# Attention stages of a two-layer decoder: keys masked to one head of a strip, weights normalised before they are turned, multiplications on GpSimd

## The chip, the cores and the metric

One NeuronCore of a Trainium2 chip runs the whole program. The metric is device time in microseconds (us) of one execution. Five engines take part: PE (TensorE, with PEld for its weight loads), DVE (VectorE), ACT (ScalarE), POOL (GpSimd) and SP, which starts transfers.

## What is computed

The reference takes 32 sequences of 128 tokens with 128 features and runs two decoder layers. Each has a self-attention with 16 heads, a cross-attention to a context of 128 tokens, and a mixture of experts:

```python
x = x + L0_attn(layernorm(x))               # 16 heads of 8, a learned bias on the scores
x = x + L0_xattn(layernorm(x), ctx)         # softmax over the queries
x = x + L0_ffn(layernorm(x))                # 8 experts, 2 per token
x = x + layernorm(L1_attn(layernorm(x)))    # 16 query heads of 64, one head of keys and values, causal
x = x + L1_xattn(layernorm(x), ctx)         # 16 heads of 8, only the 12 largest scores of a query count
x = x + L1_ffn(layernorm(x))                # 64 experts, 4 per token
```

A head's attention is `softmax(q k^T) v`; in L1_xattn every weight whose score is below the twelfth largest of its row is dropped before the softmax.

## The kernel before

The program is a sequence of stages, each a function: `layer0_attention` (both attentions of layer 0, from about 45 to 512 us of the span), layer 0's routing and experts (to 968), `layer1_self_attention` (to 1525), `layer1_cross_attention` (to 2150) and `layer1_experts` (to the end). The change touches the three attention functions.

In each of them 32 sequences pass through a chain of steps, four at a time (SL = 4 slots, each with two PSUM banks of 128x512). A step belongs to one engine and handles one sequence, or one group g of four heads of it. `timetable` (L105) is given the steps in order, each with a planned length and the steps that it follows, and a PERIOD, the planned distance between two sequences; it places each step at the first free time of its engine, modulo the period, and `run` (L151) writes every engine's queue in that order. At run time nothing but the order is left of the plan: an engine takes its queue in order, and semaphores make it wait for what it needs. So the real period is that of the slowest loop through queues and waits, whatever PERIOD says.

The steps of `layer0_attention` that matter here: `norm`, `power`, `centre` (layer norm; the power runs on POOL, L361), `turn` (transpose), `project` (q and k), `high` and `low` (q and k as a float16 value and a float16 rest), `spread` (PE, 16 products with 0/1 matrices `pick_*`, L575, then two copies on ACT, L486 and L488: each head's 8 features, high and low parts, come to stand in 32 rows), `value`, and for each group g `scores` (two products that add the bias, L597, and four products of 32 rows, L601), `row_max` (DVE, L429), `exps` (ACT, four instructions, L498). Then `turn_weights` (PE, L614) and `weights` (ACT, L504) transpose the exponentials; `weigh` (L622) multiplies them with the values and a column of ones, which gives the row sums; `heads`, `turn_heads`, `divide`, `turn_out`, `out_turned` bring the result back, divide it by the sums and transpose it; `project_out` and `add1` (L445) end the self-attention. The cross-attention's steps (`turn_ctx`, `ctx_keys`, `ctx_scores` with `col_max`, L450, `ctx_weigh` and so on) stand in the same timetable.

`layer1_self_attention` does the same with float32 scores of 64 rows (L1355, after a mask product L1351), float32 `weigh` (L1378), `divide` per group (L1259, L1261), eight transposes `turn_out` (L1385) and `project_out` (L1393). Its four layer norms per sequence include two of an earlier result (`gain_and_add`).

`layer1_cross_attention` finds the 12 largest scores per row on DVE: `top8` (L1577), then `rest` (L1583 negates the maximum for the exponent's bias, L1586 strikes the eight out), `next8` (L1594), `above` (L1601, a 0/1 mask); `exps` run on ACT (L1662), and POOL's `keep` (L1523) multiplies mask and exponentials. L1617 adds the result to x.

## Time and profile before

| | |
|---|---|
| median of 3 runs | 2622.08 us (2621.29 to 2625.05) |
| the profiled execution | 2621.88 us, its span 2620.1 us |
| PE busy | 1994.3 us (76%) |
| DVE busy | 1654.3 us (63%) |
| ACT busy | 1443.4 us (55%) |
| POOL busy | 575.7 us (22%) |
| mean granted TensorE clock | 0.822 of full speed |

The span runs from the first instruction to the last. Busy shares are means over stages that differ: in `layer1_cross_attention` DVE has the most to do, in the other two attention stages PE. So the profile is read by stage, and in a stage by sequence.

### The profile page before, as it was taken

Reading aid. Unit: us, or ns where it says so; the run is one execution under the profiler, and the core shown is the slowest. Engines: PE = TensorE matmul, PEld = TensorE weight load, DVE = VectorE, ACT = ScalarE, POOL = GpSimd, SP = SyncE. Lnnn points to the kernel's source line nnn. Section 1 sums busy time; section 2 is a strip of 40 time slices with the busy share of each in tenths; the row PEclk is TensorE's granted clock in tenths of the full one; section 3 lists DMA queues with packets and bytes.
Section 4 is the critical chain, followed back from the end, with each engine's and each line's share of the span. In section 5 each row is a group of like instructions: output and inputs, shape, how many; then the busy total and the mean of one; then the engine's idle time right before and its main releaser. Section 6 shows DMA issues by size and latency. Waiting matters only on the chain. (4 is left out here: it accounts for less than half of the span.)

```text
span 2620.1 us, 53062 instructions
## 1 busy us (share of the span) xinstructions
PE 1994.3 (76%) x17102; PEld 1519.9 (58%) x17103; DVE 1654.3 (63%) x5862; ACT 1443.4 (55%) x3660; POOL 575.7 (22%) x670
## 2 busy tenths in 40 slices
PE   4898889678999969999999946676776754377630
PEld 3565556465676758888888834454554442265520
DVE  1444444444777755666666649999999977355652
ACT  1777777416998964555555526666666642333310
POOL 1000000001101001111111112222222226753446
PEclk8999999857999988999999966656666655688875
DMA  4000000060000000000000000000000002554432
GB/s 92 6 5 5 4 5 5 1 257 25 18 10 18 2 25 1 1 0 0 0 0 0 0 12 5 4 5 4 5 5 4 2 20 88 161 185 154 149 119 60
DMA packets 92361, 95.52 MB, mean 36 GB/s; under 512 B 24338, under 2 KB 68546, under 8 KB 90178
## 3 DMA queue, kind: packets, MB, share of 16 engines
q1 hardware_dynamic: 84034, 77.09, 9.4%
q0 software_dynamic: 8192, 16.79, 2.0%
q8 instruction: 65, 1.06, 0.2%
q14 instruction: 70, 0.57, 0.1%
HBM read 49.79 MB, written 44.06 MB: 36 GB/s over the span
## 5 line engine op out<-in xcount | busy, mean ns | idle before, releaser
L950 DVE TENSOR_TENSOR f_hidden_low<-f_hidden,f_hidden_high 128x512 f16<-128x512 f32 x256 | 185.7, 731 | 106.3 <-ACT f_hidden_high L1067 105.5
L1297 ACT ACTIVATE s_ex<-s_bank,s_nmx 128x128 f32<-128x128 f32 x512 | 145.9, 368 | 160.9 <-DVE s_nmx L1252 160.9
L1523 POOL TENSOR_TENSOR c_sc<-c_over,c_ex 128x512 f32<-128x512 bf16 x128 | 148.7, 1162 | 376.6 <-DVE c_over L1601 319.0
L1662 ACT ACTIVATE c_ex<-c_sc,c_nmx 128x128 f32<-128x128 f32 x512 | 163.5, 391 | 66.0 <-POOL c_sc L1523 44.5
L1063 ACT ACTIVATE f_hidden<-f_up,f_b 128x512 f32<-128x512 f32 x256 | 174.7, 683 | 20.2 <-PE f_up L1020 20.1
L429 DVE TENSOR_REDUCE nmx<-bank 128x4 f32<-128x512 f32 x128 | 88.5, 691 | 154.2 <-PE bank L601 154.0
L1191 POOL TENSOR_TENSOR s_rstd<-s_mom,s_neghalf 128x1 f32<-128x1 f32 x128 | 70.2, 549 | 490.4 <-DVE s_mom L179 490.4
L498 ACT ACTIVATE eh<-bank,nmx 128x128 f32<-128x128 f32 x512 | 147.2, 381 | 55.3 <-DVE nmx L429 55.3
L1032 PE MATMUL f_down<-f_w_high,f_hidden_high 128*128 128x128 f16 x1024 | 174.8, 219 | 1.2 <-DVE f_hidden_low L950 1.2
L1032 PE MATMUL f_down<-f_w_low,f_hidden_high 128*128 128x128 f16 x1024 | 174.8, 219 | 0.0
L1032 PE MATMUL f_down<-f_w_high,f_hidden_low 128*128 128x128 f16 x1024 | 174.8, 219 | 0.0
L1067 ACT CAST f_hidden_high<-f_hidden 128x512 f16<-128x512 f32 x256 | 158.2, 618 | 8.1
L1940 POOL DMA_INDIRECT e_yg<-slots_out,e_address x128 | 122.6, 957 | 144.0 <-DMA slots_out<-e_yo 73.0
L1749 PE MATMUL c_bank<-c_ident,c_sc 128*128 128x128 f32 x512 | 121.0, 381 | 41.4 <-POOL c_sc L1523 40.5
L1355 PE MATMUL s_bank<-s_kt,s_qt 64*128 64x128 f32 x1024 | 151.6, 289 | 0.0
L1355 PEld LDWEIGHTS s_bank<-s_kt,s_qt 64*128 64x128 f32 x1024 | 126.7, 191 | 34.2 <-issue 34.2
L1930 POOL DMA_INDIRECT slots_in<-e_xn,e_address x128 | 126.4, 987 | 53.1 <-issue 38.7
L1586 DVE MATCH_REPLACE8 c_rest<-c_top,c_sc 128x128 f32<-128x128 f32 x512 | 135.0, 272 | 0.0
L361 POOL TENSOR_TENSOR rstd<-mom,neghalf 128x1 f32<-128x1 f32 x64 | 35.1, 549 | 426.3 <-DVE mom L411 426.3
L1378 PE MATMUL s_bank<-s_va,s_pt 128*128 128x65 f32 x1024 | 128.2, 274 | 0.3 <-ACT s_pt L1303 0.3
L1378 PEld LDWEIGHTS s_bank<-s_va,s_pt 128*128 128x128 f32 x1024 | 123.5, 193 | 4.4 <-ACT s_pt L1303 0.6
L1749 PEld LDWEIGHTS c_bank<-c_ident,c_sc 128*128 128x128 f32 x512 | 84.0, 196 | 65.8 <-issue 64.9
(375 smaller groups left out, 5725.1 us busy)
## 6 DMA issues: line engine op xcount, KB each, us to landing
slots_in<-r_zeros SPq DMA_DIRECT2D x16, 1024.0 KB
e_xg<-slots_in SPq DMA_DIRECT2D x64, 256.0 KB, 2.9
slots_out<-e_yo SPq DMA_DIRECT2D x64, 256.0 KB
f_w<-in_L_ffn_W SPq DMA_DIRECT2D x16, 256.0 KB, 3.0
e_staged<-in_L_ffn_keys SPq DMA_DIRECT2D x16, 256.0 KB, 3.7
e_staged<-in_L_ffn_values SPq DMA_DIRECT2D x16, 256.0 KB, 3.9
xres<-in_x SPq DMA_DIRECT2D x4, 512.0 KB, 6.2
cx<-in_ctx SPq DMA_DIRECT2D x32, 64.0 KB, 1.8
```

Source lines behind the costliest of these rows:

```text
L498: m = act.activation(eh[:, s, h * P:(h + 1) * P], bank[s][g % 2][:, h % HG * P:(h % HG + 1) * P], ACT.Exp, bias=nmx[:, s, h:h + 1])
L950: eng.tensor_tensor(hidden_parts[1][:, n % RING, c, :], hidden[:, n % RING, c, :], hidden_parts[0][:, n % RING, c, :], ALU.subtract).then_ ...
L1032: m = pe.matmul(down[n % DOWN][:, k * P:(k + 1) * P], hidden_parts[x][:, n % RING, c, k * P:(k + 1) * P], w2_parts[w][:, n // GROUPS, c * ...
L1063: act.activation(hidden[:, n % RING, c, :], up[j % UP][:, :], func, bias=b1[:, s, c:c + 1] if b1_dram is not None else 0.0).then_inc(hidde ...
L1067: act.copy(hidden_parts[0][:, n % RING, c, :], hidden[:, n % RING, c, :]).then_inc(hidden_high, 1)
L1297: m = act.activation(ex[:, s, h * P:(h + 1) * P], bank[s][g % 2][:, h % HG * P:(h % HG + 1) * P], ACT.Exp, bias=nmx[:, s, h:h + 1])
L1355: m = pe.matmul(out[:, j * P:(j + 1) * P], qt[r, s, HG * (g % 2) + j, :], kt[r, s, :], start=False, stop=True, skip_group_check=True, tile ...
L1378: m = pe.matmul(bank[s][g % 2][:, j * (D + 1):(j + 1) * (D + 1)], pt[:, s, h * P:(h + 1) * P], va[:, s, :], start=True, stop=True)
L1523: pool.tensor_tensor(sc[:, s, g * 512:(g + 1) * 512].rearrange("p (h k) -> p h k", h=HG), over[:, s, :, :], ex[:, s, :].rearrange("p (h k) ...
L1586: m = dve.match_replace(rest[:, s, h % HG, :], top[:, s, h, :], sc[:, s, h * P:(h + 1) * P], -3.0e38)
L1662: m = act.activation(ex[:, s, h % HG * P:(h % HG + 1) * P], sc[:, s, h * P:(h + 1) * P], ACT.Exp, bias=nmx[:, s, h:h + 1])
L1749: m = pe.transpose(bank[s][g % 2][:, j * P:(j + 1) * P], sc[:, s, h * P:(h + 1) * P], ident[:, :])
```

## The change

**Scores.** The keys' float16 parts `kh` and `kl` are multiplied on POOL by a 0/1 mask `owner` into `khm` and `klm` [128, 4 heads, 128 keys]: in the copy for head j of a strip of 32 rows only that head's 8 rows are left. One product of 32 rows by 512 columns then gives four heads' scores. Three of them (qh·khm, qh·klm, ql·khm) make a group, and two groups are computed as a pair, in turns on two row strips and into the two banks. `spread` on PE and ACT, `value` as a step of its own and the `pick_*` matrices go. `layer1_self_attention` splits q and k into float16 parts in the same way (`queries_high`, `queries_low`, `keys_low`) and runs its scores in pairs on two strips of 64 rows, without a mask by head.

**Weights.** In layer 0 and in the self-attention of layer 1, DVE sums each row of the exponentials (`total`, a reduction of 128x512 and a reciprocal, per group), POOL multiplies the exponentials by it in place (`scale`, 128x512), and only then are they transposed. `weigh` then gives the result in the transposed form that `project_out` takes, so `heads`, `turn_heads`, `divide` and `turn_out` go from `layer0_attention`, `divide` and `turn_out` from `layer1_self_attention`, where ACT's `heads` copies the result. The cross-attention of layer 1 keeps these steps.

**The rest.** `gain_and_add` has two instructions instead of four, and POOL adds a row to x ahead of it (`shift`, twice a sequence, 128x128). In `layer1_cross_attention` the negation of the maximum moves from DVE to POOL (`negate`). Planned lengths change, and with them the order of all queues; PERIOD goes from 14.5 to 17, from 16 to 17 and from 19 to 21.

The core of the diff, `layer0_attention` first:

```diff
-    PERIOD = 14.5
-    COPIES = {"qh": (0, 1), "ql": (2, 3), "kh": (0, 2), "kl": (1, 3)}
+    PERIOD = 17.0
...
-             ("pe", "value", 0.25, [("act", "spread")]),
-             ("act", "value", 0.2, [("pe", "value")])] +
+            [("pe", "project", 0.9, [("act", ("turned", 0))]),
+             ("act", "high", 0.9, [("pe", "project")]),
+             ("dve", "low", 0.6, [("act", "high")]),
+             ("pool", ("spread", 0), 1.1, [("act", "high")]),
+             ("pool", ("spread", 1), 1.1, [("dve", "low")])] +
+            [task for pair in range(2) for task in (
+                ("pe", ("scores", pair), 1.9, [("pool", ("spread", 1))] if pair == 0 else [("act", ("exps", 1))]),
+                ("dve", ("row_max", 2 * pair), 0.7, [("pe", ("scores", pair))]),
+                ("dve", ("row_max", 2 * pair + 1), 0.7, [("pe", ("scores", pair))]),
+                ("act", ("exps", 2 * pair), 1.5, [("dve", ("row_max", 2 * pair))]),
+                ("act", ("exps", 2 * pair + 1), 1.5, [("dve", ("row_max", 2 * pair + 1))]))] +
             [task for g in range(NG) for task in (
-                ("pe", ("scores", g), 0.7, [("act", "spread")] if g == 0 else [("act", "value")] if g == 1 else
-                 [("act", ("exps", g - 2))]),
-                ("dve", ("row_max", g), 0.65, [("pe", ("scores", g))]),
-                ("act", ("exps", g), 1.1, [("dve", ("row_max", g))]))] +
+                ("dve", ("total", g), 0.9, [("act", ("exps", g))]),
+                ("pool", ("scale", g), 1.1, [("dve", ("total", g))]))] +
             [task for g in range(NG) for task in (
-                ("pe", ("turn_weights", g), 0.5,
-                 [("act", ("exps", g)), ("act", ("exps", g + 2) if g < 2 else ("weights", g - 2))]),
-                ("act", ("weights", g), 0.5, [("pe", ("turn_weights", g))]))] +
-            [("pe", ("weigh", g), 0.45, [("act", ("weights", NG - 1))]) for g in range(NG)] +
-            [("act", "heads", 0.5, [("pe", ("weigh", g)) for g in range(NG)]),
...
+            def spread(s, i, n):
+                if n == 0:
+                    pool.wait_ge(t.high.sem[s], t.high.at(i, 0))
+                else:
+                    pool.wait_ge(t.low.sem[s], t.low.at(i))
+                k, masked = ((kh, khm), (kl, klm))[n]
+                pool.tensor_tensor(masked[:, s, :, :], k[:, s, :].unsqueeze(1).to_broadcast([P, HG, P]),
+                                   owner[:, :].unsqueeze(2).to_broadcast([P, HG, P]), ALU.mult
+                                   ).then_inc(t.masked.sem[s], 1)
+
+            def scale(s, i, g):
+                pool.wait_ge(t.rcp.sem[s], t.rcp.at(i, g))
+                e = eh[:, s, g * HG * P:(g + 1) * HG * P].rearrange("p (h k) -> p h k", h=HG)
+                pool.tensor_tensor(e, e, rcp[:, s, g * HG:(g + 1) * HG].unsqueeze(2).to_broadcast([P, HG, P]),
+                                   ALU.mult).then_inc(t.p.sem[s], 1)
...
+            def total_and_reciprocal(s, i, g):
+                dve.wait_ge(t.eh.sem[s], t.eh.at(i, g))
+                heads = slice(g * HG, (g + 1) * HG)
+                steps.mark(dve.tensor_reduce(total[:, s, heads],
+                                             eh[:, s, g * HG * P:(g + 1) * HG * P].rearrange("p (h k) -> p h k", h=HG),
+                                             AX_X, ALU.add))
                 steps.after()
+                dve.reciprocal(rcp[:, s, heads], total[:, s, heads]).then_inc(t.rcp.sem[s], 1)
...
+            def scores(s, i, pair):
+                if pair == 0:
+                    pe.wait_ge(t.masked.sem[s], t.masked.at(i, 1))
+                else:
+                    pe.wait_ge(t.eh.sem[s], t.eh.at(i, 1))
+                pe.sem_inc(tgate, 1)
+                for b in range(2):
+                    g = 2 * pair + b
+                    for part in range(2):
+                        pe.matmul(bank[s][b][:, :], flip16[:, :], bias[:, part, g * 512:(g + 1) * 512],
+                                  start=part == 0, stop=False, skip_group_check=True)
+                for n, (q, k) in enumerate(((qh, khm), (qh, klm), (ql, khm))):
+                    for b in range(2):
+                        g = 2 * pair + b
+                        r = slice(32 * g, 32 * g + 32)
+                        m = pe.matmul(bank[s][b][:, :], q[r, s, :], k[r, s, :, :].rearrange("p h k -> p (h k)"),
+                                      start=False, stop=n == 2, skip_group_check=True, tile_position=(32 * g, 0))
+                        if n == 2:
+                            m.then_inc(t.sh_ps.sem[s], 1)
...
+            def weigh(s, i):
+                pe.wait_ge(t.pt.sem[s], t.pt.at(i, NG - 1))
                 for j in range(HG):
...
```

`layer1_self_attention`:

```diff
+            def shift(s, i, n):
+                if n:
+                    pool.wait_ge(t.x_normed.sem[s], t.x_normed.at(i))
+                pool.sem_inc(pgate, 1)
+                x = xres[:, i * SL + s, :]
+                pool.tensor_tensor(x, x, rows[:, 2 * n + 1, :], ALU.add).then_inc(t.shifted.sem[s], 1)
...
+            def scores(s, i, pair):
+
+                if pair == 0:
+                    pe.wait_ge(t.kl.sem[s], t.kl.at(i))
                 else:
-                    pe.wait_ge(t.e.sem[s], t.e.at(i, g - 2))
+                    pe.wait_ge(t.e.sem[s], t.e.at(i, 1))
                 pe.sem_inc(tgate, 1)
+                for b in range(2):
+                    pe.matmul(bank[s][b][:, :], identb[:, :], mask[:, :, :].rearrange("p h k -> p (h k)"),
+                              start=True, stop=False, skip_group_check=True)
                 for j in range(HG):
...
```
```python
                    for n, (q, k) in enumerate(((qth, kth), (qth, ktl), (qtl, kth))):
                        for b in range(2):
                            r = slice(D * b, D * b + D)
                            m = pe.matmul(bank[s][b][:, j * P:(j + 1) * P], q[r, s, HG * pair + j, :], k[r, s, :],
```

`layer1_cross_attention`:

```diff
+                ("dve", ("top8", g), 1.15, [("act", ("scores", g))]),
+                ("pool", ("negate", g), 0.25, [("dve", ("top8", g))]),
+                ("dve", ("rest", g), 1.40, [("dve", ("top8", g))] + ([("dve", ("next8", g - 1))] if g else [])),
+                ("act", ("exps", g), 1.6, [("pool", ("negate", g))] + ([("pool", ("keep", g - 1))] if g else [])),
+                ("dve", ("next8", g), 1.15, [("dve", ("rest", g))]),
                 ("dve", ("above", g), 0.75, [("dve", ("next8", g))] + ([("pool", ("keep", g - 1))] if g else [])),
...
+            def negate(s, i, g):
+
+                pool.wait_ge(t.top8.sem[s], t.top8.at(i, g))
+                pool.tensor_tensor(nmx[:, s, g * HG:(g + 1) * HG], top[:, s, g * HG:(g + 1) * HG, 0],
+                                   minus[:, :].to_broadcast([P, HG]), ALU.mult).then_inc(t.nmx.sem[s], 1)
...
                 dve.wait_ge(t.top8.sem[s], t.top8.at(i, g))
-                dve.tensor_scalar(nmx[:, s, g * HG:(g + 1) * HG], top[:, s, g * HG:(g + 1) * HG, 0], -1.0, None,
-                                  ALU.mult).then_inc(t.nmx.sem[s], 1)
+                dve.wait_ge(t.next8.sem[s], t.next8.at(i, g - 1))
+                dve.sem_inc(vgate, 1)
```

How the queues move, at three places. PE in `layer0_attention`, steady state, before: one sequence's four groups of scores (bank10 and bank11 are the two banks of its slot), with the steps of other slots between them (`kl`, `xt` and so on are operands by name; bank01 and bank3x belong to other sequences).

```order
L582 MATMUL bank11<-wv,xt 128x128
L597 MATMUL bank10<-bias,flip16 128x512 x2
L601 MATMUL bank10<-ks,qs 128x128 x4
L656 MATMUL bank30<-xt,gk 128x128
L661 MATMUL bank31<-wvo,ct 128x128
L597 MATMUL bank11<-bias,flip16 128x512 x2
L601 MATMUL bank11<-ks,qs 128x128 x4
L622 MATMUL bank01<-pt,va 32x128 x4
L597 MATMUL bank10<-bias,flip16 128x512 x2
L601 MATMUL bank10<-ks,qs 128x128 x4
L597 MATMUL bank11<-bias,flip16 128x512 x2
L601 MATMUL bank11<-ks,qs 128x128 x4
```

Now:

```order
L598 MATMUL bank01<-ident,eh 128x128 x4
L559 MATMUL bank30<-ident,xn 128x128
L606 MATMUL bank01<-pt,va 32x128 x16
L578 MATMUL bank10<-bias,flip16 128x512 x2
L578 MATMUL bank11<-bias,flip16 128x512 x2
L584 MATMUL bank10<-khm,qh 128x512
L584 MATMUL bank11<-khm,qh 128x512
L584 MATMUL bank10<-klm,qh 128x512
L584 MATMUL bank11<-klm,qh 128x512
L584 MATMUL bank10<-khm,ql 128x512
L584 MATMUL bank11<-khm,ql 128x512
L630 MATMUL bank30<-xt,gk 128x128
```

The two groups of a pair now come together, with no other sequence's step between them, and the second pair is the last of the period.

POOL in `layer0_attention`, in the loop over turns, as a difference: the last rows of before (`power` alone), and of now the first period of a turn up to `scale` of group 3.

```order
-L361 TENSOR_TENSOR rstd<-mom,neghalf 128x1 x3
+L357 TENSOR_TENSOR rstd<-mom,neghalf 128x1
+L371 ISA
+L373 TENSOR_TENSOR eh<-eh,rcp 128x512
+L366 TENSOR_TENSOR khm<-kh,owner 128x512
+L356 ISA
+L357 TENSOR_TENSOR rstd<-mom,neghalf 128x1
+L364 REGISTER_ALU
+L366 TENSOR_TENSOR klm<-kl,owner 128x512
+L371 REGISTER_ALU
+L373 TENSOR_TENSOR eh<-eh,rcp 128x512
```

Per sequence there were two `power` (rstd). Now there come, in this order: the youngest sequence's first `power`, `scale` of group 2 of the sequence one slot older (eh), the youngest's first `spread` (khm), a `power` of a sequence two slots older, the second `spread` (klm), `scale` of group 3 of the older sequence, and behind these rows the youngest's own groups 0 and 1.

DVE in `layer1_self_attention`, in the loop, before: two groups' `row_max` (s1_nmx) and `divide` (s1_rcp, s1_ao) around a `centre` (s1_xn) and a `norm` of other slots.

```order
L1252 TENSOR_REDUCE s1_nmx<-s1_bank10 128x4
L1224 TENSOR_SCALAR s1_xn<-s1_xn,s1_mom,s1_rstd 128x128
L1252 TENSOR_REDUCE s1_nmx<-s1_bank11 128x4
L1259 RECIPROCAL s1_rcp<-s1_bank00 128x4
L92 REGISTER_ALU
L1261 TENSOR_TENSOR s1_ao<-s1_bank00,s1_rcp 128x256
L174 BN_STATS s1_stat<-s1_bank30 128x6
L92 REGISTER_ALU
L177 BN_AGGR s1_mom<-s1_stat 128x2
L92 REGISTER_ALU
L179 TENSOR_SCALAR s1_mom<-s1_mom 128x1
L1259 RECIPROCAL s1_rcp<-s1_bank01 128x4
```

Now, the same place: the `centre` stands between two `row_max`, and each `total` with its reciprocal right behind the exponentials that it sums.

```order
L1250 TENSOR_REDUCE s1_nmx<-s1_bank30 128x4
L1217 REGISTER_ALU
L1220 TENSOR_SCALAR s1_xn<-s1_xn,s1_mom,s1_rstd 128x128
L1249 REGISTER_ALU
L1250 TENSOR_REDUCE s1_nmx<-s1_bank31 128x4
L1257 TENSOR_REDUCE s1_total<-s1_ex 128x4
L92 REGISTER_ALU
L1261 RECIPROCAL s1_rcp<-s1_total 128x4
L174 BN_STATS s1_stat<-s1_bank10 128x6
L92 REGISTER_ALU
L177 BN_AGGR s1_mom<-s1_stat 128x2
L92 REGISTER_ALU
```

The products of PSUM and reciprocal have left DVE, and the reductions over s1_ex, which lies in SBUF, have come.

## Rows read from the trace of the kernel before

**Rows 1.** Page, part 2: the span in 40 slices, granted clock in tenths
```profile
PEclk8999999857999988999999966656666655688875
```

**Rows 2.** Windows: each engine's busy us (instructions), granted clock, DMA share, GB/s
```profile
300.00:360.00 60.00, 54.06 (x526) 35.71 (x524) 27.28 (x91) 43.84 (x140) 4.94 (x9) 1.00 0.02 6
...
1180.00:1260.00 80.00, 79.15 (x634) 70.56 (x633) 54.93 (x178) 40.12 (x121) 10.97 (x20) 1.00 0.00 0
...
1720.00:1800.00 80.00, 56.03 (x432) 38.74 (x431) 73.70 (x357) 53.55 (x144) 22.50 (x22) 0.63 0.01 4
...
2260.00:2620.00 360.00, 186.89 (x1792) 148.41 (x1792) 173.28 (x336) 94.12 (x160) 186.16 (x194) 0.78 0.43 135
```

**Rows 3.** One line each, once per sequence: ns min/median/max, first and last start, three stretches
```profile
L450 DVE TENSOR_REDUCE nmax<-bank x8: 278/280/281, 251.0 to 349.1; 128x1 f32<-128x128 f32 x8
...
L1281 ACT ACTIVATE s_xt<-s_bank,s_bin,s_gin x4: 475/476/477, 1195.4 to 1244.4; 128x128 f32<-128x128 f32 x4
...
L1617 DVE TENSOR_TENSOR xres<-xres,c_bank x6: 278/278/281, 1703.9 to 1795.0; 128x128 f32 x6
```

**Rows 4.** Timeline of PE in layer0_attention: start us, us, what, [idle before]
```profile
308.88 0.59 PE L597 MATMUL bank<-bias,flip 128*128 128x512 f16 x2 [0.98 <-ACT eh L498]
309.40 0.39 PE L601 MATMUL bank<-ks,qs 32*128 32x128 f16 x4
309.73 0.66 PE L630 MATMUL bank<-ident,ot 128*128 128x128 f32 x4
```

**Rows 5.** Timeline of PE in layer1_cross_attention, two row strips
```profile
1701.27 0.22 PE L1736 MATMUL c_bank<-c_ks,c_qs 32*128 32x128 f16 x1
1701.28 0.22 PE L1692 MATMUL c_bank<-c_bias,c_onesb 3*128 3x128 bf16 x1
```

**Rows 6.** Timelines of DVE and ACT in layer0_attention
```profile
304.48 0.69 DVE L429 TENSOR_REDUCE nmx<-bank 128x4 f32<-128x512 f32 x1 [2.41 <-PE bank L601]
...
308.55 0.28 DVE L406 BATCH_NORM_STATS2 stat<-xres 128x6 f32 x1
...
309.19 0.15 DVE L411 TENSOR_SCALAR mom<-mom 128x1 f32<-128x1 f32 x1
...
307.59 1.15 ACT L498 ACTIVATE eh<-bank,nmx 128x128 f32<-128x128 f32 x4
...
311.57 0.60 ACT L504 COPY pt<-bank 128x512 f32<-128x512 f32 x1
...
312.04 0.30 ACT L476 COPY xt<-bank 128x128 f32<-128x128 f32 x1
```

**Rows 7.** Prices on POOL: one line's durations, page part 5, lines of layer0's experts
```profile
L1523 POOL TENSOR_TENSOR c_sc<-c_over,c_ex x128: 1155/1162/1168, 1557.6 to 2133.3; 128x512 f32<-128x512 bf16 x128
...
L361 POOL TENSOR_TENSOR rstd<-mom,neghalf 128x1 f32<-128x1 f32 x64 | 35.1, 549 | 426.3 <-DVE mom L411 426.3
...
L990 POOL TENSOR_TENSOR f_w_low<-f_w,f_w_high 128x512 f16<-128x512 f32 x8 | 10.6, 1322 | 0.6
...
L987 POOL CAST f_w_high<-f_w 128x512 f16<-128x512 f32 x8 | 6.0, 756 | 325.1 <-DVE acc L1084 244.0 <-DMA f_w<-in_L_ffn_W 81.1
```

**Rows 8.** Timelines of DVE and POOL in layer1_cross_attention, then L1583 in all and in a window
```profile
1813.40 1.15 DVE L1583 TENSOR_SCALAR c_nmx<-c_top 128x4 f32<-128x4 f32 x1
...
1813.36 1.16 POOL L1523 TENSOR_TENSOR c_sc<-c_over,c_ex 128x512 f32<-128x512 bf16 x1 [3.42 <-DVE c_over L1601]
...
L1583 DVE TENSOR_SCALAR c_nmx<-c_top x128: 156/170/1158, 1554.0 to 2129.5; 128x4 f32<-128x4 f32 x128
...
L1583 DVE TENSOR_SCALAR c_nmx<-c_top 128x4 f32<-128x4 f32 x17 | 7.6, 449 | 0.1
```

**Rows 9.** Timeline of PE in layer1_self_attention
```profile
1241.15 0.38 PE L1351 MATMUL s_bank<-s_mask,s_identb 128*128 128x512 bf16 x1
...
1241.46 1.16 PE L1355 MATMUL s_bank<-s_kt,s_qt 64*128 64x128 f32 x8
...
1242.55 0.39 PE L1351 MATMUL s_bank<-s_mask,s_identb 128*128 128x512 bf16 x1
```

More of the change, by code:

```diff
@@ L1170, in layer1_self_attention @@
+                ("act", ("weights", g), 0.6, [("pe", ("turn_weights", g))]))] +
+            [task for pair in range(2) for task in (
+                ("pe", ("weigh", pair), 1.0, [("act", ("weights", pair + 2))]),
+                ("act", ("heads", pair), 0.6, [("pe", ("weigh", pair))]))] +
+            [("pe", "project_out", 2.1, [("act", ("heads", 1))])] +
+            normed(3, [("pe", "project_out")], "gain_and_add", 0.85), PERIOD, LATENCY, SL)
         block = ctx.enter_context(nc.Block())
```

528 lines of the change are left out of this document (222 added, 306 removed).

## The prediction, made before the changed kernel had run

> **What bounds the kernel now.** The page's slices first: the TensorE clock is full in both self-attention stages and drops in the layer 1 cross-attention and the experts [rows 1], so prices taken from one stage don't hold in another. Then the windows by stage [rows 2]. In 300:360 (layer 0) PE is busy 54.06 of 60 us, in 1180:1260 (self-attention of layer 1) 79.15 of 80, both at clock 1.00; in 1720:1800 (cross-attention) DVE is busy 73.70 of 80 and the clock is 0.63. So PE sets the first two stages and DVE the third. Third, what a sequence costs, from an instruction that occurs once per sequence [rows 3]: (349.1-251.0)/7 = 14.0 us, (1244.4-1195.4)/3 = 16.3 us and (1795.0-1703.9)/5 = 18.2 us. There are 32 sequences a stage; I count a change of the period 30 times, since the ends overlap less.
>
> The change takes load off PE and puts it on POOL and DVE. Load off the bound is worth nothing if a new loop through the queues is longer, so I add up, per stage, the loop that the new orders make.
>
> **layer0_attention: about 16.0 us instead of 14.0.** The loop runs: second pair of scores, exponentials of group 2, `total`, POOL's `scale` of group 2, both `spread`, first pair of the next sequence, exponentials of 0 and 1, and the second pair again, because `exps` of group 1 releases it.
> - A pair of scores: two bias products take 309.40-308.88 = 0.52 us [rows 4], so 0.26 each. Four of these are 1.04. The six new products have the same 512 columns; if the two strips run together that is three times 0.26, in all 1.82. With the hand-over of ACT to PE (exponentials end at 307.59+1.15 = 308.74, PE starts at 308.88) and a little for that of PE to DVE it is 2.0 [rows 4, 6].
> - `row_max` 0.69 [rows 6], after 0.3 in which the `norm` ahead of it is held by `scale` (see below).
> - DVE then has to pass `row_max` of group 3, a `centre`, two additions or maxima of 128 columns (0.28 each [rows 3]) and a `norm` (308.55 to 309.34, 0.79 [rows 6]) before `total` of group 2: 0.69+0.35+0.57+0.79 = 2.4, more than the exponentials of group 2 (1.15). `total` itself: 0.69 as the maximum of the same shape, and 0.2 for the reciprocal of four columns (L1583 takes 0.16 on as many when nothing holds it [rows 8]), 0.9.
> - POOL: `scale`, `spread`, `power`, `spread`. A multiplication of 128x512 takes 1.16 there, with 0.01 of spread over 128, and a power 0.55 [rows 7]: 3x1.16+0.55 = 4.0, and 0.1 to get there.
> - Scores 2.0, `row_max` 0.69, `exps` 1.15, `weights` 0.60 and `turned` 0.30 that stand in ACT's queue between groups 0 and 1, `exps` 1.15 [rows 6]: 5.9.
>
> Sum 2.0+0.3+0.7+2.4+0.9+4.1+5.9 = 16.3; instructions that follow at once on an engine start about 0.1 before the end of the one ahead, so 16.0. PE's own work in it is some 11 us, so it is no longer the bound. **+2.0x30 = +60 us.** Bounds: below, POOL's masks at the price of a cast, 0.76 [rows 7], nothing held and ACT's order harmless, 14.6 (+18); above, POOL at 1.32 [rows 7] and strips one after the other, 2x0.78 more, 18.0 (+120). I take 1.16, the row nearest in form (two inputs, 512 columns, float32 out). What went from PE and ACT here (16 products and two copies of `spread`, `heads`, `turn_heads`, `divide`, `turn_out`) lay beside this loop and is worth nothing.
>
> The Trainium skill (GPSIMD Engine Reference, Engine selection) speaks against the move: elementwise work on two inputs is given to VectorE, GpSimd being about twice as slow. The rows say 1.16 against 0.69; by the page's factor, an estimate, it would be 1.38 and the three in the loop 0.7 more, +20 us.
>
> **The hold.** At 1813.36 POOL starts a 1.16 us product; DVE's negation of 4 columns starts at 1813.40 and takes 1.15, where it takes 0.156 at best [rows 8]. So some DVE instructions between SBUF and SBUF stand still while POOL multiplies. Among these I count the last small step of `norm`, `centre` and the second half of `gain_and_add`, but no reduction.
>
> **layer1_self_attention: about 15.3 us instead of 16.3.** PE loses: a group of scores takes 1242.55-1241.15 = 1.40 [rows 9], four 5.6. Now a pair is two masks (0.31 each) and 24 products of 128 columns, each 0.08 (309.40 to 309.73 for four [rows 4]), 1.6 with strips together, 2.5 without: 3.2 to 5.0. Transposes and narrow products go too. PE then needs at most 15, and DVE's queue sets the loop: four `norm` 3.2, four `row_max` 2.8, four `total` 3.6, `queries_low` 2x0.69, two `gain_and_add` 1.4, two `centre` 0.7, `keys_low` 0.3: 13.3 us. POOL now multiplies 4x1.16 a sequence right beside it: `centre` of norm 2 stands between the two `row_max` while `scale` of group 3 runs, the end of `norm` 3 and of `gain_and_add` beside `scale` of 0 and 1, `centre` of norm 1 beside 2: 0.3 to 0.8 each, 2.0 in all. **-1.0x30 = -30 us.** Bounds: nothing held, 13.3 (-90); all four held for a whole 1.16 and no overlap, 17.9, but PE's old 16.3 is nearer to where a queue with slack settles (0).
>
> **layer1_cross_attention: about 17.9 us instead of 18.2.** DVE's 73.70 us are 16.8 a sequence; L1583 is 7.6/17 for each of four groups [rows 8], 1.8 that goes. 15.0 are left. But a loop goes through other engines: `low` releases `spread` on POOL, behind it stand `keep` of group 2 and the negation of group 3, which `exps` of group 3 waits for, which stands ahead of the copy of the next scores on ACT, which `top8` waits for. DVE from `top8` to `low` is the 15.0 less a quarter of its group work and the division, 3.1, and 0.8 for what the longer POOL work holds: 12.7. Then 2x1.16, the negation (between 0.16 on DVE and 0.55 for POOL's power: 0.4), exponentials 1.27 at this stage's pace and a copy 0.6, six hand-overs 0.5: 17.8 to 18.0. **-0.3x30 = -9 us.** Bounds: the same loop with a negation of 0.16 and nothing held, 16.8 (-42); POOL at 1.32 and holds doubled, 19.0 (+24).
>
> **Ends.** The chain of one sequence gets longer in layer 0 (sums and POOL where PE was), shorter in the self-attention, and setup loses a dozen small DVE instructions: between -8 and +8, taken as nothing.
>
> Sum: 60-30-9 = +21 us on the profiled execution's 2621.88, which is 0.2 below the median of the runs. Forecast **2643 us**. About 0.2%, 5.2 us, is what a measurement here tells from no change.
>
> **Rivals.**
> 1. *Faster: DVE isn't held, and POOL's masks are cheap.* If what I call held is only the form of L1583, the self-attention falls to 13.3 to 14 (-70 to -90), the cross-attention to about 17 (-36), and layer 0, with masks at 0.76 and no hold, to 14.7 (+21): about -95, 2527 us; with half of it 2580. It decides from holds below 1.0 us a sequence in the self-attention together with a layer 0 loop below 15.2. For it: no reduction or MAX8 was ever held. Against: every one of the four kinds of instruction that I count reads SBUF and writes SBUF, like L1583. Chance 0.28.
> 2. *Slower still: the strips take turns.* Products of 32 rows started 0.01 apart on two strips once [rows 5], but there one had 3 rows. If they run one after the other, layer 0 gains 2x0.78, the self-attention waits some 0.7 longer for `keys_values` behind `weigh`: +68, 2711 us. Chance 0.14. By the Trainium skill (TensorEngine Tiling (Array Packing), Key Properties) different tiles multiply in parallel, so by that page this rival falls; no row here shows two like products doing so.
> 3. *Slower: the clock.* The granted clock is 1.00 in the two windows in which PE works almost without a gap, and 0.63 and 0.78 in the two in which it often waits [rows 2]. In layer 0 PE will wait over 1 us several times a period. If the lower level is granted for a part of the stage, say a mean of 0.85, the 4 us of PE in the loop become 4.7: +21, and the self-attention loses its gain in part: 2675 us. Against: the clock was full in layer 0 with single waits of 0.98 [rows 4]. Chance 0.16.
> 4. *The forecast's own case*, with the bounds partly offsetting: 0.42, from 2605 to 2675.
>
> Faster by over 0.2%: rival 1 and a little of 4, 0.30. Within 0.2%: from 4 (and halves of 1), 0.10. Slower: 0.60. For 8 in 10 the range takes half of rival 1 and most of 2: 2575 to 2700.
>
> **What would show it.** In layer 0: one L450 per 15 to 16.5 us, PE busy near 70%, POOL over 50%, waits of PE for POOL's klm and of POOL for the reciprocal. In the self-attention: a period of 14.8 to 15.8, DVE over 90% busy with `centre` and `gain_and_add` far above 0.35 at their longest. In the cross-attention: a period within 0.5 of before, DVE less busy than 92%. I am wrong if layer 0's period is 14.5 or less, if DVE's small instructions keep their shortest times beside `scale`, or if PE is still busy over 95% in the self-attention.

## The result, and the profile after

The changed kernel takes 2656.72 us (median of 3 runs, 2650.86 to 2659.86) against 2622.08: 1.012 times as long, 95% interval 1.009 to 1.015. The forecast was 2643, range 2575 to 2700. That is the right side and near the size, but the parts show that it came out right by errors that offset each other, which is luck.

The page of the changed kernel, part 2 (the span in 40 slices: POOL's busy share and the granted clock, in tenths):

```profile
POOL 1444444431101010354455424344444435763446
PEclk8779777875699999699999965556655655598875
```

POOL has something to do in all three attention stages, and in the first nine slices, `layer0_attention`, the clock that stood at 9 and 8 [rows 1] now shows 7s as well. The same stage in one long window, before and then after (busy us and instructions of PE, PEld, DVE, ACT, POOL; granted clock, DMA share, GB/s):

```profile
100.00:500.00 400.00, 358.49 (x3345) 237.34 (x3342) 184.12 (x597) 290.16 (x937) 30.71 (x56) 0.99 0.02 5
```

```profile
100.00:500.00 400.00, 323.65 (x2182) 186.26 (x2183) 233.50 (x635) 196.57 (x703) 169.47 (x191) 0.79 0.01 4
```

PE is busy for less, 323.65 us for 358.49, though its clock fell from 0.99 to 0.79. What a sequence costs is read as in [rows 3], now over all 32 of a stage: one instruction each that occurs once per sequence, its first and last start. Before:

```profile
L450 DVE TENSOR_REDUCE nmax<-bank x32: 278/280/292, 83.2 to 508.1; 128x1 f32<-128x128 f32 x32
...
L174 DVE BATCH_NORM_STATS2 s_stat<-acc x32: 282/294/295, 976.9 to 1477.9; 128x6 f32 x28, 128x6 f32<-128x128 f32 x4
...
L1617 DVE TENSOR_TENSOR xres<-xres,c_bank x32: 277/280/288, 1592.7 to 2142.1; 128x128 f32 x28, 128x128 f32<-128x128 f32 x4
```

After:

```profile
L461 DVE TENSOR_REDUCE nmax<-bank x32: 283/284/292, 96.2 to 599.5; 128x1 f32<-128x128 f32 x32
...
L174 DVE BATCH_NORM_STATS2 s_stat<-acc x32: 276/280/285, 1068.4 to 1507.0; 128x6 f32 x28, 128x6 f32<-128x128 f32 x4
...
L1621 DVE TENSOR_TENSOR xres<-xres,c_bank x32: 280/281/289, 1615.7 to 2179.6; 128x128 f32 x28, 128x128 f32<-128x128 f32 x4
```

The same three after the change, for 20 intervals in the middle of each stage:

```profile
L461 DVE TENSOR_REDUCE nmax<-bank x21: 283/283/286, 167.0 to 501.3; 128x1 f32<-128x128 f32 x21
...
L174 DVE BATCH_NORM_STATS2 s_stat<-acc x21: 276/279/284, 1124.0 to 1407.7; 128x6 f32 x21
...
L1621 DVE TENSOR_TENSOR xres<-xres,c_bank x21: 280/280/283, 1689.8 to 2070.1; 128x128 f32 x21
```

| | before | after | difference |
|---|---|---|---|
| layer 0 attention, a sequence: (last - first)/31 | 13.71 us | 16.24 us | +2.53 |
| the same in the middle of the stage | 14.0 us [rows 3] | 16.7 us | +2.7 |
| start of the first of these | 83.2 | 96.2 | +13 |
| start of the last of these | 508.1 | 599.5 | +91 |
| first `norm` of the self-attention | 976.9 | 1068.4 | +92 |
| self-attention, a sequence | 16.16 us | 14.15 us | -2.01 |
| the same in the middle of the stage | 16.3 us [rows 3] | 14.2 us | -2.1 |
| first result of the cross-attention | 1592.7 | 1615.7 | +23 |
| cross-attention, a sequence | 17.72 us | 18.19 us | +0.47 |
| the same in the middle of the stage | 18.2 us [rows 3] | 19.0 us | +0.8 |
| last result of the cross-attention | 2142.1 | 2179.6 | +38 |
| end of the span | 2620.1 | 2654.9 | +35 |

So layer 0 loses 91 us (13 of them until its first sequence is through), the self-attention gives back 68, the cross-attention loses 15. The forecast had +60, -30 and -9. In layer 0 and in the cross-attention the last two or three intervals of a stage are short (10.66 and 4.58 us at the end of layer 0), since no younger sequence stands in the queues any more, so (last - first)/31 lies below the period. The forecast's periods, 16.0, 15.3 and 17.9 us, are to be held against the middle of the stages: 16.7, 14.2 and 19.0.

POOL's new prices, over all their executions (ns min/median/max):

```profile
L366 POOL TENSOR_TENSOR khm<-kh,owner x32: 1038/1040/1042, 51.3 to 572.2; 128x512 f16<-128x512 f16 x32
...
L373 POOL TENSOR_TENSOR eh<-eh,rcp x128: 1038/1039/1044, 60.0 to 587.7; 128x512 f32<-128x512 f32 x128
```

A mask or a scaling takes 1.04 us, not the 1.16 of `keep` [rows 7] that I had taken. And what POOL holds of DVE:

```profile
L1220 DVE TENSOR_SCALAR s_xn<-xres,s_mom,s_rstd x32: 345/346/1044, 1072.5 to 1511.7; 128x128 f32 x28, 128x128 f32<-128x128 f32 x4
L1220 DVE TENSOR_SCALAR s_xn<-s_xn,s_mom,s_rstd x32: 346/707/710, 1074.6 to 1514.3; 128x128 f32<-128x128 f32 x32
...
L422 DVE TENSOR_SCALAR mom<-mom x64: 153/153/155, 43.6 to 595.8; 128x1 f32<-128x1 f32 x64
```

`centre` of the third norm, which stands beside `scale`, takes 0.707 us in the middle and 0.346 at best; of the second norm's 7 of 32 are held. In the kernel before, without `scale` beside them, all 64 took 0.335 to 0.345 us. The last step of `norm` (L422, one column) is never held: 153 to 155 ns, and 153 to 156 in the self-attention. DVE's timeline of the self-attention, the ends of one sequence's round (start, us, what):

```profile
1221.72 0.82 DVE L1232 SCALAR_TENSOR_TENSOR xres<-s_y,s_rstd,xres 128x128 f32 x1
1222.47 1.28 DVE L1240 TENSOR_TENSOR s_qtl<-s_bank,s_qth 128x512 f16<-128x512 f32 x2
...
1230.94 0.71 DVE L1220 TENSOR_SCALAR s_xn<-s_xn,s_mom,s_rstd 128x128 f32<-128x128 f32 x1
...
1235.42 0.85 DVE L1232 SCALAR_TENSOR_TENSOR xres<-s_y,s_rstd,xres 128x128 f32 x1
1236.19 1.27 DVE L1240 TENSOR_TENSOR s_qtl<-s_bank,s_qth 128x512 f16<-128x512 f32 x2
```

From L1240 to L1240 it is 1236.19-1222.47 = 13.7 us, in which no gap is longer than 0.21 us (many are 0.15, ahead of an instruction that needs the result of the one before it). Held are the second half of one of the two `gain_and_add` (0.82 and 0.85; the other one, at 1226.05, took 0.35) and that `centre` (0.71): 0.5 and 0.4, 0.9 a sequence.

### The profile page after: what moved, and what is told of

It is laid out like the page before. It is cut to its first block and busy times, and to the rows that moved or that the text cites. A ratio compares the mean times of both kernels' runs of the same rounds, so it can differ in the third digit from the quotient of the medians.

```text
span 2654.9 us, 49878 instructions
## 1 busy us (share of the span) xinstructions
PE 1886.9 (71%) x15150; PEld 1262.3 (48%) x15151; DVE 1746.0 (66%) x5810; ACT 1381.9 (52%) x3564; POOL 1023.8 (39%) x1245
## 5 line engine op out<-in xcount | busy, mean ns | idle before, releaser
L373 POOL TENSOR_TENSOR eh<-eh,rcp 128x512 f32<-128x512 f32 x128 | 133.0, 1039 | 308.0 <-DVE rcp L451 308.0
L1656 ACT ACTIVATE c_ex<-c_sc,c_nmx 128x128 f32<-128x128 f32 x512 | 163.5, 390 | 154.0 <-POOL c_nmx L1522 153.9
L1186 POOL TENSOR_TENSOR s_ex<-s_ex,s_rcp 128x512 f32<-128x512 f32 x128 | 135.2, 1056 | 84.2 <-DVE s_rcp L1261 83.6
L1728 PE MATMUL c_bank<-c_ident,c_sc 128*128 128x128 f32 x512 | 134.4, 415 | 46.4 <-POOL c_sc L1529 45.7
L508 ACT COPY pt<-bank 128x512 f32<-128x512 f32 x128 | 77.5, 610 | 153.3 <-PE bank L598 153.0
L440 DVE TENSOR_REDUCE nmx<-bank 128x4 f32<-128x512 f32 x128 | 82.5, 686 | 107.9 <-PE bank L584 107.9
L1728 PEld LDWEIGHTS c_bank<-c_ident,c_sc 128*128 128x128 f32 x512 | 93.3, 214 | 90.1 <-issue 77.2
L961 POOL CAST f_w_high<-f_w 128x512 f16<-128x512 f32 x8 | 6.0, 755 | 324.5 <-DVE acc L1058 244.0
L578 PE MATMUL bank<-bias,flip 128*128 128x512 f16 x256 | 88.7, 483 | 59.7 <-POOL klm L366 32.9
```

Source lines behind the costliest of these rows:

```text
L1656: m = act.activation(ex[:, s, h % HG * P:(h % HG + 1) * P], sc[:, s, h * P:(h + 1) * P], ACT.Exp, bias=nmx[:, s, h:h + 1])
L1728: m = pe.transpose(bank[s][g % 2][:, j * P:(j + 1) * P], sc[:, s, h * P:(h + 1) * P], ident[:, :])
```

## The experiments

Theories. *Loop*: each stage's period is the sum of a loop through the queues as the prediction describes it. *Clock*: in layer 0 the loss is TensorE's lower clock, and the loop alone is shorter. For the other stages: *hold* (POOL's work stops DVE) against *queues* (DVE's and PE's work alone).

### One stage changed at a time

Three kernels, each with one of the three functions changed and the other two as before (the edit is that function's part of the diff).

> Only layer0_attention is the changed one, the other stages are those of before. If the stages add up as the traces say (one sequence per 16.24 us on average instead of 13.71, times 31 intervals), 78 us are lost: 2700 us, with the stage's clock at 0.8 to 0.85 as in the changed kernel. If the low clock of that stage came from its neighbours or from the changed program as a whole, the loss would be nearer to the 60 us of the forecast's loop: 2680.

Measured 2723.24 us, 1.038 times before (1.0356 to 1.0405).

> Only layer1_self_attention is the changed one. By the traces a sequence takes 14.15 us instead of 16.16, times 31: 62 us less, 2560 us, faster than both kernels. If its gain in the changed kernel is only the shift of a boundary to the next stage, less than 30 us come: above 2592.

Measured 2549.16 us, 0.9703 (0.9678 to 0.9729).

> Only layer1_cross_attention is the changed one. By the traces 18.19 us a sequence instead of 17.72, times 31: 15 us more, 2637 us. By the forecast's loop 9 us less: 2613.

Measured 2635.59 us, 1.0055 (1.0028 to 1.0082).

Layer 0 alone costs 101 us, more than the 78 expected: its period in that run was (608.4-95.3)/31 = 16.55, and with 12 us of a later start the trace has 100 of it. The self-attention alone saves 73, the cross-attention alone costs 14. The three add up to +42; together they measured +35. The low clock of layer 0 belongs to that stage, not to its neighbours: with them as before it is 0.77 in 100:500, a little below the 0.8 to 0.85 expected. And the self-attention's part of the change is by itself a faster kernel than both.

### Layer 0: clock or loop

More work for PE, in the changed kernel, into columns of the slot's bank that nothing reads:

```diff
                 if pair == 0:
+                    pe.wait_ge(t.low.sem[s], t.low.at(i))
+                    for n in range(8):
+                        pe.matmul(bank[s][1][:, 2 * P:4 * P], flip16[:, :], bias[:, 0, 0:2 * P],
+                                  start=True, stop=True, skip_group_check=True)
                     pe.wait_ge(t.masked.sem[s], t.masked.at(i, 1))
```

> The changed kernel with eight more products of 256 columns per sequence in layer0_attention (into columns that nothing reads), while PE waits for POOL's khm and klm; at full clock they take about 0.9 us, at the low one 1.8. If the clock costs what the slow stretches show, PE's extra work raises the granted clock and the stage gets shorter or stays: 2640 to 2657 us. If the clock is no part of the loss, the stage stays or gets longer by up to 0.8 us a sequence: 2657 to 2680.

Measured 2619.1 us, 0.9991 of before (0.9972 to 1.001): 38 us less than the changed kernel, by adding eight products a sequence, and 21 below the range expected. The control has the wait without the products:

> Control for the run with eight more products in layer0_attention (2619.1): the changed kernel with the same added wait of PE for low, without the products. If those products helped through the clock: as the changed kernel, 2657 us. If the wait (another order of arrival on PE) was what helped: 2620.

Measured 2658.3 us, 1.0133 (1.0094 to 1.0173), as the changed kernel. So it was not the wait. The window 100:500 of the two, with the products and without:

```profile
100.00:500.00 400.00, 323.01 (x2612) 198.64 (x2604) 257.64 (x702) 217.34 (x781) 185.71 (x208) 0.95 0.02 4
```

```profile
100.00:500.00 400.00, 328.04 (x2155) 190.10 (x2159) 230.39 (x626) 194.50 (x698) 166.11 (x186) 0.76 0.01 4
```

The clock is 0.95 with them and 0.76 without; more sequences pass (DVE does 257.64 us of work in the same 400 us instead of 230.39). (Last - first)/31 is (553.2-90.6)/31 = 14.92 us with them and (605.6-95.4)/31 = 16.46 without.

What the low clock does to the loop is seen in the changed kernel itself, in two pairs of scores, 7 us apart (timeline of PE: start, us, what, [idle before, ended by]):

```profile
538.87 1.80 PE L578 MATMUL bank<-bias,flip 128*128 128x512 f16 x4 [1.05 <-POOL klm L366]
540.61 0.60 PE L584 MATMUL bank<-khm,qh 32*128 32x512 f16 x2
541.01 0.63 PE L584 MATMUL bank<-klm,qh 32*128 32x512 f16 x2
...
542.00 0.47 PE L598 MATMUL bank<-ident,eh 128*128 128x128 f32 x1
...
546.12 1.02 PE L578 MATMUL bank<-bias,flip 128*128 128x512 f16 x4 [0.41 <-ACT eh L502]
547.08 0.39 PE L584 MATMUL bank<-khm,qh 32*128 32x512 f16 x2
547.31 0.38 PE L584 MATMUL bank<-klm,qh 32*128 32x512 f16 x2
...
547.83 0.38 PE L630 MATMUL bank<-xt,gk 128*128 128x128 f32 x1
```

Two strips' products run together (a row x2 lasts as long as one product). PE had stood idle for 1.05 us ahead of the first pair, which takes 542.00-538.87 = 3.13 us at a granted clock of 0.52, nearly all of it at the lower level (1.2 GHz). The second takes 547.83-546.12 = 1.71 at 1.00 (2.4 GHz). Two pairs lie on the loop, so it is 2.8 us a period longer where both are slow. Over all pairs that start in 100:500, the rows' lengths come to 4.82 us a period in the changed kernel and 3.75 with the eight products: 1.1 of the 1.2 us by which the products shorten the period in the middle of the stage (16.7 to 15.5).

The loop without the low clock can be read where PE is fast for several periods: in the changed kernel from 471 to 516 us (clock 0.97), with the eight products from 370 to 505 (clock 1.00):

```profile
L461 DVE TENSOR_REDUCE nmax<-bank x4: 283/284/285, 471.4 to 516.3; 128x1 f32<-128x128 f32 x4
```

```profile
L461 DVE TENSOR_REDUCE nmax<-bank x10: 283/283/284, 370.8 to 505.4; 128x1 f32<-128x128 f32 x10
```

That is (516.3-471.4)/3 = 15.0 us and (505.4-370.8)/9 = 15.0 us. So of the changed kernel's 16.7 us, 15.0 are loop and 1.7 are clock. One round of that loop with the eight products, from a first pair of scores by way of the second pair to the next sequence's first pair (PE, then POOL from `scale` of group 2 to klm):

```profile
328.86 1.02 PE L582 MATMUL bank<-bias,flip 128*128 128x512 f16 x4
...
334.23 1.02 PE L582 MATMUL bank<-bias,flip 128*128 128x512 f16 x4 [1.25 <-ACT eh L502]
...
343.77 1.02 PE L582 MATMUL bank<-bias,flip 128*128 128x512 f16 x4
```

```profile
340.07 1.04 POOL L373 TENSOR_TENSOR eh<-eh,rcp 128x512 f32<-128x512 f32 x1 [3.44 <-DVE rcp L451]
...
342.58 1.04 POOL L366 TENSOR_TENSOR klm<-kl,owner 128x512 f16<-128x512 f16 x1
```

First pair to second pair 5.37 us (5.9 in the prediction), second pair to `scale` 5.84 (6.4), `scale` to the next first pair 3.70 (4.0): 14.9 in all, and each link ends in the wait that the prediction named.

What is left of the loop at full clock was tested by its order on POOL: the older sequence's `power` goes behind the second `spread`.

```diff
+            queue = order["pool"]
...
+            for n in [n for n, task in enumerate(queue) if task[0] == "power" and task[3] == 1]:
+                queue[n], queue[n + 1] = queue[n + 1], queue[n]
             run(pool, order["pool"], TURNS, {"power": power, "spread": spread, "scale": scale})
```

> The run with eight more products (2619.1), and in POOL's queue of layer0_attention the power of the older sequence goes behind the second spread instead of ahead of it. If POOL's scale, spread, power, spread lie on the loop that sets the period at full clock, 0.5 us a sequence is saved, 16 us: 2603. If another engine's queue sets it, 2619.

Measured 2606.67 us, 0.996 (0.9935 to 0.9985), 12 us less than with the products alone. POOL's timeline in the new order:

```profile
333.10 1.04 POOL L373 TENSOR_TENSOR eh<-eh,rcp 128x512 f32<-128x512 f32 x1 [3.43 <-DVE rcp L457]
...
335.09 1.04 POOL L366 TENSOR_TENSOR klm<-kl,owner 128x512 f16<-128x512 f16 x1
```

`scale` to the end of klm (L366, second) was 342.58+1.04-340.07 = 3.55 us and is 335.09+1.04-333.10 = 3.03: 0.52 less. (Last - first)/31 fell by 0.41, to (542.1-92.2)/31 = 14.51, but a part of that is the clock, 0.97 in 100:500 instead of 0.95. Where the clock is 1.00, here from 301 to 464 us, the period fell from 15.0 to (463.9-301.8)/11 = 14.7:

```profile
L467 DVE TENSOR_REDUCE nmax<-bank x12: 281/283/283, 301.8 to 463.9; 128x1 f32<-128x128 f32 x12
```

So POOL's queue does lie on the loop, as the prediction said, but of the 0.52 only 0.22 come through (14.96 to 14.74); what sets the period below that was not looked for.

### The strips

In the changed kernel's layer 0 the three products of one group are written before those of the other, so that the two strips no longer alternate in the program:

```diff
-                for n, (q, k) in enumerate(((qh, khm), (qh, klm), (ql, khm))):
-                    for b in range(2):
+                for b in range(2):
+                    for n, (q, k) in enumerate(((qh, khm), (qh, klm), (ql, khm))):
```

> The changed kernel; in layer0_attention the three products of one group come before the three of the other, so the two row strips no longer alternate and the products run one after the other, 0.65 us longer per pair at full clock. If what counts is the loop, the first group is ready as early as now and the second 0.65 later, when the maximum of the first is done: nothing is lost in the loop, and PE has 1.3 us more to do per sequence, which may raise the granted clock as the eight added products did: 2620 to 2657 us. If the running together of the strips is what keeps the loop short: 2690 to 2700.

Measured 2650.32 us, 1.0115 (1.0081 to 1.0148), (594.6-96.3)/31 = 16.07. This is no test of strips one after the other, for PE did not run them so:

```profile
312.33 0.40 PE L584 MATMUL bank<-khm,qh 32*128 32x512 f16 x2
312.55 0.39 PE L584 MATMUL bank<-klm,qh 32*128 32x512 f16 x2
312.77 0.39 PE L584 MATMUL bank<-khm,ql 32*128 32x512 f16 x2
```

Each kind of product still comes twice at a time, the two strips' starts 0.01 us apart, as in the changed kernel: the second strip's first product, written fourth, started with the first strip's first. (So PE is not strictly in the order of its queue where two strips are concerned.) PE had no more to do, 322.43 us in 100:500 for 323.65, and the clock was 0.80 for 0.79. What the running together is worth in layer 0 was not measured.

The same in the self-attention (the loop over b outermost), with the other stages as before:

> The run with only layer1_self_attention changed (2549.2 us); its scores' products go through one strip after the other, 0.66 us longer per pair, 1.3 a sequence. If DVE's queue (86.5 of 100 us busy) sets the stage: 2545 to 2560 us. If PE (82.7 of 100 us) sets it, 1.3 times 31: 2590.

Measured 2560.65 us, 0.9768 (0.9743 to 0.9792), 11 us more than with the strips alternating; the period is (1426.2-980.0)/31 = 14.39 instead of (1421.1-983.1)/31 = 14.13. Here the strips were parted for the most part. The ninth, tenth and last start among one pair's products:

```profile
1154.79 0.22 PE L1376 MATMUL s_bank<-s_kth,s_qtl 64*128 64x128 f16 x1
1154.80 0.26 PE L1376 MATMUL s_bank<-s_kth,s_qth 64*128 64x128 f16 x2
...
1155.42 0.22 PE L1376 MATMUL s_bank<-s_kth,s_qtl 64*128 64x128 f16 x1
```

The first strip's twelve products begin at 1154.33; the second strip joins with the row x2, when three of them are still to come. The pair's products start over 1.09 us, alternating over 0.62 (1155.32 to 1155.94 in the run without this edit). So PE has not the 1.3 us more of the expectation but 0.9 a sequence, and that cost 0.26. In 1140:1220 PE is busy 69.60 of 80 us instead of 64.62, DVE 68.58 instead of 70.25: DVE is the nearer to a bound when they alternate, PE has room, and neither is quite alone.

### Cross-attention: the negation

The stage's change alone, with all queues in the same order, but the negation on DVE behind `top8`:

```diff
                 m.then_inc(t.top8.sem[s], 1)
+                dve.wait_ge(t.top8.sem[s], t.top8.at(i, g))
+                dve.tensor_scalar(nmx[:, s, g * HG:(g + 1) * HG], top[:, s, g * HG:(g + 1) * HG, 0], -1.0, None,
+                                  ALU.mult).then_inc(t.nmx.sem[s], 1)
...
             def negate(s, i, g):
-                pool.wait_ge(t.top8.sem[s], t.top8.at(i, g))
-                pool.tensor_tensor(nmx[:, s, g * HG:(g + 1) * HG], top[:, s, g * HG:(g + 1) * HG, 0],
-                                   minus[:, :].to_broadcast([P, HG]), ALU.mult).then_inc(t.nmx.sem[s], 1)
+                pass
```

> As the run with only layer1_cross_attention changed (2635.6 us), all queues in the same order, but the negation is done by DVE right behind top8 instead of by POOL. If that stage is longer because ACT's exponentials wait for a negation that stands behind keep and spread in POOL's queue (about 154 us of such waits in the changed kernel), it gets shorter although DVE is held for up to 1.1 us in places: 2600 to 2625 us. If the longer loop is that of low, spread and keep whatever the negation does, or if DVE's own work sets it, the time stays or rises by the negation's mean of 0.46 us a group, 1.8 a sequence: 2636 to 2690.

Measured 2672.49 us, 1.0188 (1.0151 to 1.0225): 37 us more than with POOL. So in this queue the negation off DVE is a gain, and by subtraction the stage loses by the rest of its change (masks on POOL, another order); these two were not tried apart. In its new place on DVE it is hardly held (ns min/median/max; compare L1583 in [rows 8], up to 1158):

```profile
L1595 DVE TENSOR_SCALAR c_nmx<-c_top x128: 169/170/535, 1552.0 to 2179.3; 128x4 f32<-128x4 f32 x128
```

Four times 0.17, and four waits for `top8` to end, are about the 1.0 us by which the period grew ((2193.4-1599.5)/31 = 19.16 for 18.15): DVE's queue has no room for them.

With ACT doing it ahead of the exponentials (in short, `act.activation(nmx, top, ACT.Identity, scale=-1.0)`, then a wait for itself):

> The same, but ACT does the negation, just ahead of the exponentials that use it (some 0.2 to 0.3 us of ACT per group; in the stage ACT is busy 60 of 100 us). If POOL's queue holds the negation back: 2590 to 2620, less than with DVE, since nothing is held. If DVE's 83 of 100 us and the loop through low and spread set the stage: 2630 to 2640.

Measured 2638.23 us, 1.006 (1.0038 to 1.0082), no different from POOL. The negation's place in POOL's queue is not the loss either. The loop itself is in the changed kernel's timelines, POOL, ACT and DVE in turn (start, us, what, [idle before, ended by]):

```profile
1770.78 1.03 POOL L1515 TENSOR_TENSOR c_klm<-c_kl,c_owner 128x512 f16<-128x512 f16 x1
1771.78 1.15 POOL L1529 TENSOR_TENSOR c_sc<-c_over,c_ex 128x512 f32<-128x512 bf16 x1
1772.90 0.19 POOL L1522 TENSOR_TENSOR c_nmx<-c_top,c_minus 128x4 f32<-128x4 f32 x1
...
1773.18 1.28 ACT L1656 ACTIVATE c_ex<-c_sc,c_nmx 128x128 f32<-128x128 f32 x4 [1.11 <-POOL c_nmx L1522]
1774.37 1.04 ACT L1649 COPY c_sc<-c_bank 128x512 f32<-128x512 f32 x2
...
1775.07 0.87 DVE L1581 MAX8 c_top<-c_sc 128x8 f32<-128x128 f32 x4 [0.16 <-ACT c_sc L1649]
```

klm, `keep`, the negation, the exponentials, the copy and `top8` follow one another without a gap, 1770.78 to 1775.07, and klm follows `low` on DVE, which starts at 1769.84. That is the loop that the prediction named, and in this round it closes with a wait of 0.16 us. But it is not what DVE mostly waits for. DVE's waits from 1600 to 2100 us, in some 27 sequences (us in all, times, the longest):

```profile
DVE c_rcp L1612 <- PE c_bank L1744: 41.0, 27, 1.7
DVE c_xn L1565 <- POOL c_rstd L1506: 20.2, 26, 0.8
...
DVE c_top L1581 <- ACT c_sc L1649: 1.7, 5, 0.6
```

Ahead of `divide` (L1612) DVE waits 1.5 us a sequence for PE, ahead of `centre` 0.8 for POOL's `power`, and ahead of `top8` only 5 times. In the kernel before, DVE does not wait at either of these two places in the same window. From `low` to `top8` it is 5.2 or 5.3 us in 13 of the 32 rounds, like the one above; in the other 19 DVE waits 1.72 us ahead of `divide`, `top8` does not wait at all, and it is 5.65 or more. So in most rounds the wait for PE's results ends last, by 0.4 us. What puts those results late was not tested.

### A version that beats both

Layer 0 as before, the self-attention as changed, and the cross-attention as before in which only the negation leaves DVE, for ACT or for POOL:

> The changed layer1_self_attention with the layer 0 of before, and the cross-attention of before in which only the negation of the maximum is moved from DVE to ACT, ahead of the exponentials. If the negation off DVE is worth the 37 us that putting it back cost: 2512 us. If it pays only beside the changed queue: 2549.

Measured 2538.97 us, 0.9673 (0.9653 to 0.9692), the period of the cross-attention (2061.6-1522.4)/31 = 17.39. That is 10 us below the run with only the self-attention changed, neither the 37 nor the nothing that was expected.

> The same with the negation on POOL, planned as in the changed kernel, and without the masks on POOL. If POOL's queue is short enough without the masks: 2505 to 2520 us, at most 5 from the run with ACT. If POOL's keep ahead of it holds the negation back as long as DVE was held: 2535 to 2549.

Measured 2526.2 us, 0.9624 (0.9603 to 0.9644), period (2050.2-1524.5)/31 = 16.96. 96 us are gained on the kernel before. Against the run with only the self-attention changed it is 23 us, less than the 37 that putting the negation back had cost, and 13 from the run with ACT, not 5 at most; the range expected is missed by 6. ACT's exponentials wait 67.0 us in all for POOL's negation, 153.9 in the changed kernel. The step on POOL also changes the order of the other queues, and what each does was not tried.

## Why the prediction was right, and which of its steps were not

- **Which engine sets which stage**: right, and right that load taken off PE would be worth nothing where a new loop is longer. PE was busy a tenth less in 400 us of layer 0, and the stage grew.
- **Layer 0, 16.0 us a sequence**: measured 16.7 in the middle of the stage, but as 15.0 of loop and 1.7 of clock. The failed step is the sum of the loop, 1.0 too long. Its terms: POOL's four in a row 3.55 for 4.0 (1.04 for 1.16 apiece); the hold on `norm`'s last step 0 for 0.3; each pair of scores 1.71 for 1.82. The order of the loop was right: one round is made up of the links that were named. But of the 0.52 us that moving `power` took off POOL's link only 0.22 came through, so another path lies close behind. That 16.0 is near the time measured is luck.
- **Rival 3, the clock** (chance 0.16, +21 us): it came, and larger. At 1.7 us a sequence it is some 50 us of layer 0 (an estimate, 1.7 times 30), of which the eight products gave back 38. I had treated it as an alternative to the loop; it was a part beside it. Before, the clock was full where PE worked without gaps [rows 2]; the change put waits for POOL into PE's queue, and the price should have stood in the sum.
- **Ends, 0**: layer 0's first `col_max` comes 13 us later, outside the 8 that I gave; the clock in 45:100 is 0.70 instead of 0.84. How the 13 divide between that and the longer chain was not tried. The self-attention's ends gave 6 back.
- **Self-attention, 15.3 us**: measured 14.2. The failed step is the hold, 2.0 us. The rows show 0.9: one `centre` and one half of a `gain_and_add`, and nothing for `norm`'s last step. 13.3 us of DVE's work was nearly right as the base (12.8, the 13.7 of the round less the 0.9), and with 0.9 us more of PE costing 0.26, PE is hardly the bound. This is a part of rival 1 come true, 38 us better than forecast.
- **Cross-attention, 17.9 us**: measured 19.0 in the middle of the stage, and the sign was wrong, for the forecast had 0.3 less than before. The loop is the one named, and its part from `low` to `top8` was about right (5.2 us for 5.1). The failed step is DVE's part from `top8` to `low`, 12.7 us, which I took as work and holds alone; it takes 13.5, for DVE also waits there, 0.8 us for `power` ahead of `centre` and some 2 us once in four sequences (11.7 us in 6 times from 1600 to 2100). And the prediction has no term for the wait for PE ahead of `divide`, which ends 0.4 us after the named loop in most rounds. With the negation back on DVE the stage is 1.0 us longer still, so the 1.8 us that I credited are 1.0 to 1.2 (by the period, and by 37 us over 31).
- **Rival 2, the strips taking turns**: wrong in its premise, as they run together. By the Trainium skill (TensorEngine Tiling (Array Packing), Key Properties) different tiles multiply in parallel; the trace agrees, both strips' products start at 547.31 and last 0.38 us together. Its price was seen only in the self-attention, where parting them for the most part cost 0.26 us a sequence; in layer 0 they could not be parted by the order of the program.
- **GpSimd at half of VectorE's speed**, which the Trainium skill (GPSIMD Engine Reference, Engine selection) gives for work on two inputs: the 0.69 us that the prediction put beside it is a maximum, with one input. Like with like, the subtraction that leaves a float16 rest of 128x512 takes 1.32 us on POOL (L990, the middle of 8) and 0.69 on DVE (L950, the middle of 256), a factor of 1.9, as the page has it. The masks and scalings of the change took 1.04 us on POOL; their price on DVE was not measured.
- **The sum**: +21 forecast, +35 measured. The three errors are +31 in layer 0, -38 in the self-attention, and about +21 in the cross-attention with its end; they offset. The sign was no safer than the parts: with the error of the self-attention alone the sum would have been 17 us faster than before. Two smaller sums do not come out of their own terms: with masks at 0.76 and no hold rival 1's layer 0 is 14.9, not 14.7, and with the 0.9 of ACT's order off as well the lower bound is 14.0, not 14.6. Neither entered the forecast.
- **The signs that were to show it**: in layer 0 the interval was to be 15 to 16.5 us, PE busy near 70% and POOL over 50%; in 100:500 they were 81% and 42%, and the interval 16.7 in the middle. The self-attention's period lay below the 14.8 to 15.8, DVE's share in 1140:1220 was 86%, not over 90, and the cross-attention's period was 0.8 from before, not within 0.5. Of the signs of being wrong, one came in part: `norm`'s last step kept its shortest time beside `scale`, `centre` did not.

Open: how much of the cross-attention's loss is its clock (0.56 in 1580:2160 after the change, 0.63 in 1560:2120 before) was not tried, nor how the self-attention's gain divides between float16 scores and the weights normalised first.

## What to carry to other kernels

Sum the loop through the queues, not the loads: an operation moved to an idle engine is free only if that engine's queue is not on the way from one sequence to the next. Removing work from TensorE can slow the work that remains: here its clock was 0.99 while it worked almost without gaps and 0.79 with less work and waits in between. Read the granted clock by stage before counting on a lighter PE. When an order of instructions is changed to test something, look in the trace whether the engine followed it. And try the parts of a change one by one: here one of three was worth 73 us, one cost 101.

## What was not expected

Eight products a sequence whose result nobody reads made the program 38 us faster than the changed kernel, by lifting the granted clock in layer 0 from 0.79 (0.76 in the control) to 0.95. Three products of one strip, written ahead of three of another, ran beside them all the same, 0.01 us apart. And DVE's instructions are not all held alike: between SBUF and SBUF, 128 columns took up to 1.04 us instead of 0.35 beside a POOL product, one column was not held once in 192.
